# Attention with experts: plain scores on the other two heads of a step, and row maxima that reach the stacks without a transpose

## The diff under test

In a step, turned scores use heads j and j + 1 of the group. The plain scores now use the other two heads, so they read other rows of the stacks. Their queries are taken with a stride of `NB` = 4 (queries n, n + 4, n + 8, ...) instead of 128 neighbours. The row maxima are written negated, and for one head the 4 maxima of a partition are 4 neighbouring queries; a transfer takes them from 128 partitions, 4 elements each, to one row of the q stack. The transpose on TensorE, the negation on VectorE and their use of a score bank are gone. The wait for the transfers has one semaphore for each parity.

```diff
-        maxima = sb("maxima", [P, 2, UNITS], F32)
-        shift = sb("shift", [UNITS, 2, P], F32R)
+        minus_max = sb("minus_max", [P, 2, UNITS], F32R)
...
-                    if k == 1 and not at_end(b, g):
-                        uses.append(("max", g, 0))
...
+        def maxima_at(b, par, g):
+            if at_start(b, g):
+                return LEAD_S
+            if g:
+                return s_use(b, par, "unit", g - 1, UNITS - 1)[0] + 1
+            return s_use(b - 1, 1 - par, "unit", GROUPS - 1, UNITS - 1)[0] + 1
...
+        def other_pair(k):
+            return (k + 2) % GROUP
...
                     sp.dma_start(q_stack[row:row + 1, g, :].bitcast(F32),
-                                 shift[j * NB:(j + 1) * NB, par, :].bitcast(F32)).then_inc(shift_loaded, 16)
+                                 minus_max[:, par, j * NB:(j + 1) * NB].bitcast(F32)).then_inc(shift_loaded[par], 16)
...
-                        load_shift((g + 1) % GROUPS, (g + 1) % 2, s_use(b, par, "max", g)[0] + 1)
+                        load_shift((g + 1) % GROUPS, (g + 1) % 2, maxima_at(b, par, g))
...
-                n, j = k // GROUP, k % GROUP
+                n, j = k // GROUP, other_pair(k)
                 s_free(use)
                 rows = slice(j * ROWS, (j + 1) * ROWS)
-                pe.matmul(ps_s[:, at, :], q_stack[rows, g, n * P:(n + 1) * P], k_stack[rows, g, :],
+                pe.matmul(ps_s[:, at, :], q_stack[rows, g, n:T:NB], k_stack[rows, g, :],
                           start=True, stop=True, tile_position=(j * ROWS, 0)).then_inc(s_filled, 1)
...
-            def turn_maxima(use, at, par, maxima_at):
-
-                pe.wait_ge(s_freed, maxima_at)
-                pe.transpose(ps_s[0:UNITS, at, 0:P], maxima[:, par, :], ident[:, :]).then_inc(s_filled, 1)
...
-                n, j = k // GROUP, k % GROUP
-                dve.tensor_reduce(maxima[:, par, j * NB + n:j * NB + n + 1], ps_s[:, at, :], AX_X,
-                                  ALU.max).then_inc(s_freed, 1)
-
-            def make_shift(use, at, par):
-                dve.wait_ge(s_filled, use + 1)
-                dve.tensor_scalar(shift[:, par, :], ps_s[0:UNITS, at, 0:P], -1.0, None,
-                                  ALU.mult).then_inc(s_freed, 1)
+                n, j = k // GROUP, other_pair(k)
+                dve.tensor_reduce(minus_max[:, par, j * NB + n:j * NB + n + 1], ps_s[:, at, :], AX_X,
+                                  ALU.max, negate=True).then_inc(s_freed, 1)
```

More of the change, by code:

```diff
@@ L175, in attention_block @@
         stacks_loaded = [sem(f"stacks_loaded{g}") for g in range(GROUPS)]
-        shift_loaded = sem("shift_loaded")
+        shift_loaded = [sem("shift_loaded0"), sem("shift_loaded1")]
         s_filled = sem("s_filled")
@@ L192, in attention_block @@
         PER_T = GROUPS * UNITS + len(EXTRA)
-        LEAD_S = 2 * UNITS + 1
-        PER_S = GROUPS * (UNITS + 1) + 2
+        LEAD_S = 2 * UNITS
+        PER_S = GROUPS * UNITS + 2
         assert LEAD_T % BANKS == 0 and PER_T % BANKS == 0 and 2 * PER_S % SLOTS_S == 0
@@ L316, in _ @@
                 load_stacks(0, 0, g)
-            load_shift(0, 0, UNITS + 3)
+            load_shift(0, 0, UNITS)
             def body(b, par):
@@ L539, in _ @@
                     use += 1
-                    if (G, k) == (1, 1):
-                        turn_maxima(use, use % SLOTS_S, 0, UNITS)
-                        use += 1
                     kind = {(1, 4): "xa", (1, 9): "q", (1, 12): "k", (1, 15): "v"}.get((G, k))
@@ L548, in body @@
                 for g in range(GROUPS):
-                    G = b * GROUPS + g
                     g2 = (g + 2) % GROUPS
-                    pe.wait_ge(shift_loaded, G * (16 * GROUP) + 16 * GROUP)
+                    pe.wait_ge(shift_loaded[g % 2], b * (32 * GROUP) + (g // 2 + 1) * (16 * GROUP))
                     if ahead(b, g):
@@ L567, in body @@
                             values(b - 1, GROUPS - 1, 1 - par, m + NB, h)
-                        if s == 0 and not at_end(b, g):
-                            use, at = s_use(b, par, "max", g)
-                            turn_maxima(use, at, (g + 1) % 2, use - 2 if ahead(b, g) else use)
                         if s == 4 and g % 2 == 0 and not at_start(b, g):
@@ L709, in _ @@
                     use += 1
-                    if (G, k) == (1, 1):
-                        make_shift(use, use % SLOTS_S, 0)
-                        use += 1
             def body(b, par):
@@ L718, in body @@
                             take_maxima(*s_use(b, par, "unit", g, k), g % 2, k)
-                        if k == 1 and not at_end(b, g):
-                            make_shift(*s_use(b, par, "max", g), (g + 1) % 2)
                         if k == 9 and g == 2:
```

## The computation

```python
xn = _layernorm(x)                       # x: (16, 512, 128)
x = x + attention(xn) + experts(xn)

def attention(x):                        # H = 16 heads of 8
    xn = layernorm(x) * ln_g + ln_b
    q, k, v = xn @ Wq + bq, xn @ Wk + bk, xn @ Wv + bv     # each (B, T, H, 8)
    attn = jnp.einsum('bnhd,bmhd->bnmh', q, k) / sqrt(8)
    w = jax.nn.softmax(attn, axis=2)
    return jnp.einsum('bnmh,bmhd->bnhd', w, v).reshape(B, T, D)
```

## The kernel as it stood

| | before |
|---|---|
| time, median of 3 runs | 1258.04 us (1257.87 to 1258.41) |
| profiled execution, its own time | 1259.29 us |
| its span | 1256.2 us |
| PE busy | 1131.8 us (90%) |
| DVE busy | 1007.3 us (80%) |
| ACT busy | 882.1 us (70%) |
| POOL busy | 615.7 us (49%) |
| from 520 to 1220 us: ACT exponentials x962 | busy 519.5 us, idle before them 87.0 us |
| from 700 to 880 us: granted clock, share of full speed | 1.00 |
| DMA queue of the hardware | 102992 packets, 100.14 MB, 31.3% of 16 engines |

### One profiled run, no edit

How to read it: one execution, slowest core, us unless ns; L and a number is a source line. 1 busy time by engine, 2 the same in 40 slices (tenths; PEclk the granted TensorE clock), 3 DMA queues, 4 the chain that set the end, 5 groups by cost and what they waited for, 6 DMA issues and landing times.

```text
span 1256.2 us, 28256 instructions
## 1 busy us (share of the span) xinstructions
PE 1131.8 (90%) x8392; PEld 607.3 (48%) x8392; DVE 1007.3 (80%) x1914; ACT 882.1 (70%) x1624; POOL 615.7 (49%) x583
## 2 busy tenths in 40 slices
PE   3499996089999966999999999999999999999997
PEld 1277885067888853333444444444444444444332
DVE  6599975057887866669999999999999999999992
ACT  4455664067777741568888888888888888888887
POOL 4467777533333322235634644654653653563732
PEclk9799999589999985569999999999999999999999
DMA  7033633156666633113233323332333233323420
GB/s 223 26 103 122 206 126 115 42 155 177 177 186 183 185 95 67 26 36 77 65 67 84 67 58 78 68 69 65 76 72 66 65 76 68 68 67 68 94 51 28
DMA packets 111243, 117.66 MB, mean 94 GB/s; under 512 B 11600, under 2 KB 77520, under 8 KB 111184
## 3 DMA queue, kind: packets, MB, share of 16 engines
q1 hardware_dynamic: 102992, 100.14, 31.3%
q0 software_dynamic: 8192, 16.79, 4.4%
HBM read 47.68 MB, written 30.93 MB: 63 GB/s over the span
## 4 chain that ended last, share of the span: by engine, by line
PE 55%; issue 3%; ACT 2%; POOL 1%; DVE 1%; DMA 1%; POOLq 0%; ACTq 0%; SPq 0%; DVEq 0%
PE ps_out L511 21%; PE ps_t L498 17%; PE ps_s L489 9%; PE ps_t L462 2%; PE ps_s L462 1%; PE ps_t L480 1%; PE ps_s L520 1%; PE ps_t L481 1%; PE ps_t L482 1%; DVE maxima L681 1%; ACT oT L622 1%; ACT probs L641 1%; POOL routed L361 1%; DMA q_stack<-q_terms 0%; POOL xaT_lo L392 0%
## 5 line engine op out<-in xcount | busy, mean ns | idle before, releaser
L681 DVE TENSOR_REDUCE maxima<-ps_s 128x1 f32<-128x512 f32 x1024 | 641.1, 685 | 79.9 <-PE ps_s L489 75.8
L641 ACT ACTIVATE probs<-ps_t 128x512 f32<-128x512 f32 x1024 | 552.3, 596 | 93.4 <-PE ps_t L498 81.8
L511 PE MATMUL ps_out<-probs,v_one 128*18 128x256 f32 x4096 | 328.4, 394 | 8.1 <-ACT oT L622 4.7
L498 PE MATMUL ps_t<-q_stack,k_stack 32*128 32x512 f32 x1024 | 274.5, 505 | 1.4 <-ACT probs L641 1.4
L489 PE MATMUL ps_s<-k_stack,q_stack 32*128 32x512 f32 x1024 | 226.9, 414 | 7.4 <-DMA q_stack<-q_terms 6.1
L498 PEld LDWEIGHTS ps_t<-q_stack,k_stack 32*128 32x128 f32 x1024 | 107.9, 185 | 196.8 <-ACT probs L641 142.9
L1226 POOL DMA_INDIRECT slots_dram<-xn,slot_in x128 | 135.6, 1059 | 61.1 <-issue 41.2
L511 PEld LDWEIGHTS ps_out<-probs,v_one 128*18 128x18 f32 x4096 | 69.5, 96 | 186.1 <-ACT probs L641 113.3
L361 POOL DMA_INDIRECT routed<-routed_dram,slot_tile x128 | 123.4, 964 | 36.9 <-issue 34.7
L1421 POOL TENSOR_TENSOR t_w<-t_w_raw,t_w 128x768 fp32r<-128x768 f32 x39 | 72.2, 1851 | 130.8 <-ACT t_w L1517 130.8
L489 PEld LDWEIGHTS ps_s<-k_stack,q_stack 32*128 32x128 f32 x1024 | 119.9, 192 | 15.0 <-DVE maxima L681 7.0
(11 more groups left out here) (172 smaller groups left out, 1690.6 us busy)
## 6 DMA issues: line engine op xcount, KB each, us to landing
k_stack<-k_terms SPq DMA_DIRECT2D x64, 256.0 KB, 3.7
q_stack<-q_terms SPq DMA_DIRECT2D x64, 256.0 KB, 4.1
t_w_raw<-experts_dram SPq DMA_DIRECT2D x39, 384.0 KB, 3.3
t_xt<-slots_dram SPq DMA_DIRECT2D x39, 256.0 KB, 3.8
routed_dram<-t_y_out SPq DMA_DIRECT2D x39, 256.0 KB, 3.4
xn<-x_dram SPq DMA_DIRECT2D x16, 256.0 KB, 5.3
s_xt<-xnT SPq DMA_DIRECT2D x16, 256.0 KB, 2.9
s_res<-x_dram SPq DMA_DIRECT2D x16, 256.0 KB, 3.1
```

Of the source, the lines that this page charges most:

```text
L498: pe.matmul(ps_t[:, t_bank(b, off), :], k_stack[rows, g, m * P:(m + 1) * P], q_stack[rows, g, :], start=True, stop=True, tile_position=(j ...
L511: mm = pe.matmul(ps_out[j * ROWS:j * ROWS + 2 * PAIR_ROWS, cols], v_one[:, par, m, g * GROUP + j, c0:c0 + 2 * PAIR_ROWS], probs[:, m, j, c ...
L641: act.activation(probs[:, m, j, :], ps_t[:, t_bank(b, off), :], ACT.Exp).then_inc(t_freed, 1)
L681: dve.tensor_reduce(maxima[:, par, j * NB + n:j * NB + n + 1], ps_s[:, at, :], AX_X, ALU.max).then_inc(s_freed, 1)
```

## Measured

Change in run time: -1.7%.

The changed kernel takes 1235.4 us (1234.85 to 1240.94, 4 runs), against 1257.95 us (1256.3 to 1258.41) before: a ratio of 0.9833, 95% interval 0.9803 to 0.9862. That is 22.6 us less, where 42 us were forecast. The profiled execution is the longest of the four, 1240.94 us, with a span of 1239.1 us.

What follows compares the result with a forecast made beforehand. Attention was taken as bound by TensorE with VectorE close behind. Groups falling from 11.67 to 11.0 us were to save 0.65 us x 64 = 42 us of 1258 us, giving 1216 us, range 1195 to 1245 us.

Steps and rivals of the forecast that it cites:

- 42 us from 64 shorter groups: Attention: each group falls to 11.0 us, 0.65 us less, times 64 groups, so 42 us saved.
- group of 11.67 us: Attention before the change: 60 groups in 700 us, 11.67 us each, the base for both engines' estimates.
- The plain scores follow 0.11 us sooner.: TensorE's plain scores, on free row blocks, follow turned ones about 0.11 us sooner, 8 times a group.
- The strided weights may expose 0.1 us in a step.: Plain scores' weight reads: 0.1 us exposed in each of 512 steps without overlap gain gives 1296 us; slower 0.08.
- an overlap that gives nothing: Plain and turned scores on TensorE: if overlap gives nothing, 1245 us at no cost, 1296 us with stride exposed.
- Transposes off the path: 13 us; negations: 17 us of VectorE.: Row maxima: dropping the transpose saves TensorE 64 x 0.21 = 13 us; VectorE loses 64 negations, 17 us.
- The transfers with 512 pieces: Transfers of the maxima, 512 pieces of four elements: nothing expected, since maxima are whole nearly 11 us before their scores.
- Two engines so close won't both run full; I take 11.0 us a group.: Attention group: TensorE at 10.6 us and VectorE at 10.3 us share four score banks, so 11.0 us is taken.

## Afterwards

### Why the prediction had the direction right and half of the size, for the wrong reason

**The main cause.** The gain of 22.6 us comes from the start of attention, not from a saving in each of its 64 groups. Attention runs through 16 batches of 4 groups; a group has 8 steps, and a step is a pair of plain score matmuls (for the row maxima), a pair of turned ones (for the exponentials) and half a block of values; each batch makes two outputs. Before, TensorE stood at 1.2 GHz from 509 to about 553 us of the run, with a step of 2.14 us instead of 1.22 us; with the change it is at 2.4 GHz from about 512 us. The first output comes 20.6 us earlier (532.08 instead of 552.64 us), 3.2 us of which were there before the first turned scores, most of it ahead of attention. In the steady part a batch takes 46.05 us, before 45.94 us. A kernel that had the other pair of heads in the first 6 of 64 groups, and was otherwise the one before, took 1240.4 us against 1257.8 us: 17.4 us of the 22.6 us, with the clock full from about 518 us. (At the full clock the other pair saves 1.4 us in a batch of 4 groups, so an estimated 2 us of the 17.4 us are work saved in those 6 groups.) The change with the pair put back, that is, with plain and turned scores on the same two heads and all else as changed, took 1260.8 us, with a late clock. For the other 5 us no run names a cause.

The forecast had no term for the clock, and expected its 42 us from 64 shorter groups, which did not come. That the time still fell within its 1195 to 1245 us is luck: one effect that it left out, the earlier clock, stood in for the saving that another, the stride, took away. The forecast took its group of 11.67 us from stretches after 520 us; 33 us of those 700 us were at half clock. At the full clock a group took 45.94 / 4 = 11.49 us. The 0.91 of the granted clock in 520 to 700 us was there to be read.

**"The plain scores follow 0.11 us sooner."** The mechanism was right and is shown: they now begin together with the turned ones, and with the other pair alone the shortest step fell from 1.22 to 0.99 us and a batch from 46.0 to 44.6 us. For the shortest step the estimate was too small, 0.11 us for what is 0.23 us, and it fitted the changed kernel's 1.12 us only because the stride takes the other half. For the mean of the 32 steps of a batch it was too large: 1.4 us in a batch is 0.04 us in a step, since most steps are not the shortest. The Trainium skill, "TensorE: Matmul & The Clock Gate", Part 3: Packing small matmuls, says that a weight load overlaps running matmuls only if its row group differs. By that rule the old plain pair had to wait. The trace agrees in that the matmuls of the two pairs began 0.33 us apart before and now begin together. It does not show the rule to be strict: before the change the plain weight loads began 0.11 us after the turned ones (847.53 and 847.42 us), while the records of the turned matmuls on the same rows ran on to 847.93 us.

**"The strided weights may expose 0.1 us in a step."** This was put up as the way to a slower kernel, at 8%, and only together with an overlap that gives nothing; in the sum of 1216 us it stood at nothing. It was the term that failed. The load of 32 x 128 weights with a stride of four elements takes 303 ns against 181 ns; with neighbouring queries, and all else of the change in place, a batch takes 44.1 us instead of 46.05 us and the kernel 1206.9 us instead of 1235.4 us. (That kernel subtracts another query's maximum before the exponential. The amount of work is the same, so it prices the stride, but it is no replacement.) The stride costs 28 us, more than the change gained. It cost as much as the pair and the missing transposes had brought in a batch, so that the steady part came out even. The Trainium skill, "Advanced Engine Details and Errata", SBUF Cachelines, says that a different line of 16 bytes at each access has a penalty, and gives no size. Four elements of 4 bytes are such a step, and the measured load, 1.67 times as long, agrees.

The stride costs most once the plain pair goes at the same time as the turned one. There the values begin 0.56 us after the scores with the stride and 0.43 to 0.44 us without; in other steps with the stride, where the two plain loads take 0.42 us together instead of 0.31 us, it is 0.65 us (844.89 to 845.54 us). Behind a turned pair of the same rows the strided load is hidden in some steps, which still take 1.22 us, and not in others: with the pair put back a plain matmul took 417 ns in the mean instead of 392 ns, and a batch 46.37 us instead of 45.94 us, though its transposes were gone. No run has the stride with neither the other pair nor the missing transposes, so its cost by itself is not known.

**"Transposes off the path: 13 us; negations: 17 us of VectorE."** With the other pair in place and no stride, removing both was worth 0.5 us in a batch (44.58 to 44.09 us) and 10 to 12 us in all (1219.1 to 1206.9 us, with 1.4 us between the two measurements of the kernel before). Without the pair, and with the stride, the three together were worth nothing (1260.8 against 1259.1 us). Of the 0.84 us in a batch that TensorE was to save, at most 0.5 us is seen; where the rest went is not shown. The transfers with 512 pieces were rightly taken as free: they take 3.60 us to issue, no row waits for them, and the kernel of 1206.9 us has them all.

**"Two engines so close won't both run full; I take 11.0 us a group."** (11.67 - 11.0 is 0.67 us, 43 us in 64 groups; the forecast has 0.65 us and 42 us.) Measured 11.51 us, against 11.49 us before at the same clock. VectorE's idle time before maxima from 700 to 1060 us did not fall but rose, from 28.6 to 32.1 us, while its negations went. Without the stride it is 25.1 us. So the two engines did not run full, as forecast, but that is not what took the saving. Without the stride a group takes 44.09 / 4 = 11.02 us, close to the 11.0 us of the forecast, though it comes down from 11.49 us and not from 11.67 us.

**What stays open.** Why the clock comes up early. In the kernel before TensorE stood at 1.2 GHz for over 40 us without a gap (20.00 us busy in the 20 us from 520 and from 540 us), so being busy was not enough. Just ahead of that it had 2.4 GHz for some 3.4 us and fell back at 509 us, after TensorE had waited 1.4 us; the change with the pair put back never had that short rise, and its clock came up as late. With the other pair at the start the clock was full 10 to 12 us after the first turned scores in five kernels, and without it 47 to 50 us after them in three. One of each has useless matmuls added in the lead-in, meant to bring it up early. They moved the first turned scores to 530 us and left that delay as it was; the kernel before with them got its clock at about 580 us, kept falling back in a loop that was not touched, and took 1399 us. So the runs tie the early clock to the other pair at the start, which is shown to be enough; a mechanism is not shown. Nor is it shown why that one kernel kept falling back, when the changed kernel with the same added work did so only near 1170 us.

### What to carry to other kernels

Before a saving per step is multiplied by the number of steps, measure the period between two repeated marks at the full clock, and price the stretches at half clock by themselves: here they hid a steady part that gained nothing. Test each part of a change alone, since a layout that saves a transpose may cost more through strided weights than the transpose did, above all where matmuls overlap. Try small matmuls that stand next to each other on different row blocks: the change of one index was worth 40 us here, the early clock included. A forecast that comes out right in total can have two wrong terms that cancel; only parts measured alone tell.

### What the runs showed of the hardware that was not expected

- A weight load of 32 x 128 fp32 elements takes 181 ns from neighbours and 303 ns at a stride of four elements; the matmul's own record grows from 492 to 614 ns where the plain pair overlaps the turned one, and from 392 to 394 ns in the median (392 to 417 ns in the mean) where both are on the same rows.
- Plain and turned pairs on four different row blocks can start within 0.01 us of each other, and the values then begin 0.43 us after them; on the same two blocks they begin 0.66 us after the first pair.
- The granted clock can stay at 1.2 GHz for over 40 us while TensorE shows no gap. In the kernel before with 22 + 32 matmuls added ahead of attention's turned scores it fell back from 2.4 GHz for some 50 us at a time (0.84, 0.50, 0.50 and 0.88 in the 20 us stretches from 720 us), again and again (outputs 38.01 us apart, not 22.4). The kernel took 140 us more, 24 us of them by the time of its first turned scores. The Trainium skill, "TensorE: Matmul & The Clock Gate", Part 1, has the clock released by activity; this trace does not agree for the stretch from 509 to 553 us of the kernel before, and the measurement decides.
- 512 pieces of 16 bytes in four transfers take 1.1 us more to issue than 16 pieces of 512 bytes in as many transfers (3.60 against 2.54 us), and the packets of the hardware's queue rise from 102992 to 137808 with no wait for them.
